# Four cross-attention layers in one kernel: new orders for the attention of layers one and two, two operations moved to GpSimd, and softmax sums from a column of ones in layer four

**Trace summary.** The page is one execution under the profiler, slowest core; times in us unless marked ns, Lnnn a source line. Parts: engine busy times, 40 slices in busy tenths (PEclk is TensorE's granted clock), DMA queues, the critical chain, the costliest instruction groups (busy, mean ns, idle before and its releaser), DMA issues. The chain is left out here.

```text
span 2338.4 us, 48266 instructions
## 1 busy us (share of the span) xinstructions
PE 2195.6 (94%) x18208; PEld 1807.5 (77%) x18208; DVE 1478.7 (63%) x2838; ACT 1317.5 (56%) x3812; POOL 676.4 (29%) x650
## 2 busy tenths in 40 slices
PE   6999979999888999999999999999999899999989
PEld 4666646777677888888888888888887786776678
DVE  5778753444464666656666766666666538999963
ACT  4777753555443554444445544444444549999953
POOL 4443310111170423030201503030101506677740
PEclk9999998999989999999999999999999999999999
DMA  4000010000011101010100101010000201000000
GB/s 131 16 15 11 2 55 1 2 2 2 2 37 50 36 26 37 1 46 1 31 16 10 34 13 37 1 37 1 1 1 1 109 19 39 2 2 2 2 10 28
DMA packets 33666, 50.62 MB, mean 22 GB/s; under 512 B 2592, under 2 KB 22048, under 8 KB 32416
## 3 DMA queue, kind: packets, MB, share of 16 engines
q1 hardware_dynamic: 33440, 47.53, 6.5%
HBM read 45.43 MB, written 2.10 MB: 20 GB/s over the span
## 5 line engine op out<-in xcount | busy, mean ns | idle before, releaser
L690 ACT ACTIVATE l_probs<-l_s_psum,l_neg_max 128x129 f32<-128x129 f32 x512 | 181.7, 368 | 266.5 <-DVE l_neg_max L753 266.5
L777 DVE TENSOR_TENSOR x<-x,l_o_psum 128x512 f32<-128x512 f32 x256 | 176.0, 687 | 188.8 <-PE l_o_psum L644 186.8
L2536 ACT ACTIVATE l_probs<-l_probs,l_neg_max 128x128 f32<-128x128 f32 x512 | 211.0, 535 | 0.0
L675 ACT ACTIVATE l_KT<-l_k_psum,cols 128x512 f32<-128x512 f32 x128 | 88.2, 689 | 197.4 <-PE l_k_psum L114 197.4
L1289 DVE TENSOR_REDUCE l_neg_max<-l_psum 128x2 f32<-128x512 f32 x256 | 164.5, 682 | 48.5 <-PE l_psum L1081 48.4
L522 POOL TENSOR_TENSOR l_head_w_high<-l_head_raw,one 128x768 fp32r<-128x768 f32 x30 | 44.5, 1483 | 516.5 <-PE l_o_psum L644 516.5
L2366 POOL TENSOR_TENSOR l_probs<-l_probs,l_mask_add 128x512 f32<-128x512 f32 x128 | 161.8, 1285 | 78.8 <-DVE l_probs L2594 78.8
L1220 ACT ACTIVATE l_PT<-l_psum 128x512 f32<-128x512 f32 x256 | 132.2, 602 | 56.3 <-PE l_psum L1109 53.6
L644 PE MATMUL l_o_psum<-l_head_w_high,l_context_low 128*128 128x256 f32 x512 | 155.3, 303 | 8.8 <-DVE l_context_low L758 8.8
L758 DVE SCALAR_TENSOR_TENSOR l_context_low<-l_c_psum,cols,l_context_high 128x512 fp32r<-128x512 f32 x128 | 95.8, 748 | 105.5 <-ACT l_context_high L682 104.7
L2536 ACT ACTIVATION_READ_ACCUMULATOR l_probs<-l_probs,l_neg_max 128x1 f32 x512 | 155.2, 336 | 0.0
(11 more groups left out here) (303 smaller groups left out, 6604.6 us busy)
## 6 DMA issues: line engine op xcount, KB each, us to landing
l_head_raw<-in_l_heads SPq DMA_DIRECT2D x32, 384.0 KB, 3.0
l_w<-in_l_w SPq DMA_DIRECT2D x4, 1024.0 KB, 10.0
l_ctx_in<-in_ctx_T SPq DMA_DIRECT2D x16, 256.0 KB, 5.4
l_value_raw<-in_l_values SPq DMA_DIRECT2D x8, 512.0 KB, 3.5
l_value_rows<-in_l_rows SPq DMA_DIRECT2D x8, 512.0 KB, 4.9
l_x_in<-in_x_T SPq DMA_DIRECT2D x16, 128.0 KB, 2.3
l_x_in<-in_ctx_T SPq DMA_DIRECT2D x16, 128.0 KB, 2.6
values<-in_l_w SPq DMA_DIRECT2D x2, 1024.0 KB, 5.9
```

Of the source, the lines that this page charges most:

```text
L690: last = act.activation(probs[:, i, :], scores[:, i // 2, i % 2, :], ACT.Exp, bias=neg_max[:, i:i + 1], scale=1.0, accum_out=den[:, i:i + 1])
L777: dve.tensor_tensor(out=x, in0=x, in1=o_bank[:, :], op=ALU.add).then_inc(o_free, 1)
L2536: last = act.activation(p, p, ACT.Exp, bias=neg_max[:, s % SCORES3, m:m + 1], scale=1.0, accum_out=den[:, u % 2, 4 * r + m:4 * r + m + 1])
```

**Old kernel.**

| What | Before |
|---|---|
| median of 3 runs | 2342.87 us |
| profiled execution, its own time | 2340.46 us |
| span of its trace | 2338.4 us |
| TensorE busy | 2195.6 us (94%) |
| VectorE busy | 1478.7 us (63%) |
| ScalarE busy | 1317.5 us (56%) |
| GpSimd busy | 676.4 us (29%) |
| granted TensorE clock, mean | 0.982 of full speed |

**Computes.**

```python
# first layer: channels as tokens' width, 128 wide, 256 tokens per sequence, head size 8
q = layer_norm(transpose(x + pos)); kv = layer_norm(transpose(ctx + pos))
Q, K, V = split(q @ Wq), split(kv @ Wk), split(kv @ Wv)
attn = einsum('bhqd,bhkd->bhqk', Q, K) / sqrt(DH)
y = merge(einsum('bhqk,bhkd->bhqd', softmax(attn), V)) @ Wo
r = y + q
out = transpose(gelu(layer_norm(r) @ W1 + b1) @ W2 + b2 + r)

# second layer: 128 queries from the first layer's result x, 256 keys: the context's 128 tokens
# (some masked) and x's own 128; head size 16
q = latents @ q_w + q_b
kv = concat([ctx, latents]) @ kv_w + kv_b
attn = softmax(where(mask, einsum(q, k) / DH, -inf))
out = gelu(rmsnorm(attn @ v @ out_w + out_b + latents) @ mlp_w1 + b1) @ mlp_w2 + b2 + latents

# third layer: two cross-attentions with head size 128, not touched

# fourth layer: self-attention, then cross-attention on the context, each 128 x 128, head size 16
scores = einsum('bhqd,bhkd->bhqk', q, k) / sqrt(HD)
scores = scores * mask - 10000.0 * (1.0 - mask)
ctx = einsum('bhqk,bhkd->bhqd', softmax(scores), v)
x = x + merge(ctx) @ w_o + b_o
```

**Change tried.** In the first layer every entry of the order table is new. Its rows are placed in pairs, two banks back to back. The cutting of the maxima into two parts goes from VectorE to GpSimd, with the same two operations; VectorE's maxima of a unit wait for GpSimd's parts of the unit two before. In the second layer every entry of the table is new and no operation changes. In the fourth layer the exponents drop their accumulated sums; column 16 of each head's 32-wide slot of V, which was zero, is set to one, and the reciprocal is taken from the product's column 16 in PSUM, inside the share step, in place of a step of its own ahead of it. The fourth layer's table is otherwise unchanged.

```diff
 AT0 = {
-    "place": (-6.09,),
+    "place": (-5.54,),
...
-    "round": (-2.48,),
-    "blocks": (-2.2,),
+    "round": (-2.2,),
+    "blocks": (-1.25,),
...
-    "rows": (0.62, 0.63, 0.68, 0.74, 0.77, 0.8, 0.84, 0.84,
-             0.86, 0.89, 1.02, 1.08, 1.17, 1.27, 1.3, 1.32),
-    "maximum": (0.55, 0.81, 0.84, 0.96, 0.99, 1.1, 1.19, 1.27,
-             1.29, 1.32, 1.37, 1.52, 1.52, 1.52, 1.52, 1.52),
-    "parts": (1.52,),
-    "neg_T": (1.38,),
-    "neg_T_a": (1.72,),
-    "score": (1.57, 1.75, 1.89, 2.16),
+    "rows": (-1.52, -1.5199, -1.37, -1.3699, -1.22, -1.2199, -1.19, -1.1899,
+             -1, -0.9999, -0.93, -0.9299, -0.82, -0.8199, -0.74, -0.7399),
+    "maximum": (-1.2, -1.08, -0.99, -0.96, -0.92, -0.85, -0.65, -0.65,
+             -0.46, -0.45, -0.45, -0.4, -0.38, -0.37, -0.34, -0.3),
+    "parts": (-1.21,),
+    "neg_T": (-0.64,),
+    "neg_T_a": (-0.15,),
+    "score": (-0.54, -0.22, 0.04, 0.16),
...
-    "context": (1.91, 2.38),
+    "context": (0.04, 0.33),
...
-    "renormed": (4.55,),
+    "renormed": (2.6,),
...
# GpSimd, first layer (VectorE had the same function before)
+            def neg_parts_of(u):
+                for i in range(12, 16):
+                    emptied(pool, "rows", u, i)
+                if u:
+                    filled(pool, "neg_T", u - 1)
+                by_group = neg_parts[:, :, :].rearrange("p q (g n) -> p q g n", g=4)
+                exact = neg_max[:, u % 2, :, :].rearrange("p q (g n) -> p q g n", g=4)
+                high = by_group[:, :, :, 0:4]
+                pool.tensor_copy(high, exact).then_inc(high_done, 1)
+                pool.wait_ge(high_done, u + 1)
+                pool.tensor_tensor(out=by_group[:, :, :, 4:8], in0=exact, in1=high, op=ALU.subtract).then_inc(parts_done, 1)
...
# VectorE, first layer, maximum(u, i)
+                if u >= 2 and i == 0:
+                    dve.wait_ge(parts_done, u - 1)
...
 AT1 = {
-    "x_T": (-4.74,),
-    "x_T_a": (-5.23,),
+    "x_T": (-6.21,),
+    "x_T_a": (-6.67,),
...
-    "rows": (-3.3, -2.91, -2.87, -2.6, -2.47, -2.4, -2.33, -2.33),
+    "rows": (-4.97, -4.95, -4.34, -4.25, -4, -4, -4, -4),
...
-    "score": (-1.98, -1.37),
+    "score": (-3.64, -2.99),
...
-    "normed": (2.15,),
+    "normed": (2.28,),
...
# ScalarE, fourth layer, exponents(u, r)
-                if u >= 2 and r == 0:
-                    act.wait_ge(rden_done, u - 1)
                 for m in range(4):
                     p = probs[:, s % SCORES3, m, :]
-                    last = act.activation(p, p, ACT.Exp, bias=neg_max[:, s % SCORES3, m:m + 1], scale=1.0,
-                                          accum_out=den[:, u % 2, 4 * r + m:4 * r + m + 1])
+                    last = act.activation(p, p, ACT.Exp, bias=neg_max[:, s % SCORES3, m:m + 1], scale=1.0)
...
# VectorE, fourth layer
+            dve.memset(V[:, :, :, 16:17], 1.0).then_inc(V_cleared, 1)
...
-            def reciprocal(u):
-                dve.wait_ge(exp_done, 4 * u + 4)
-                dve.reciprocal(rden[:, u % 2, :], den[:, u % 2, :]).then_inc(rden_done, 1)
-
             def share(u):
                 bank, full, free, k = work("untangle", u)
                 dve.wait_ge(full, k + 1)
-                dve.wait_ge(rden_done, u + 1)
+                slot = bank[:, :].rearrange("p (x t d) -> p x t d", x=8, t=2)
+                by_head = rden[:, :, :].rearrange("p (x t) n -> p x t n", x=8)
+                dve.reciprocal(by_head, slot[:, :, :, 16:17]).then_inc(rden_done, 1)
```

More of the change, by code:

```diff
@@ L819 @@
 AT0 = {
-    "place": (-6.09,),
[L821 to L827, removed]
-    "round": (-2.48,),
-    "blocks": (-2.2,),
-    "value": (0.5,),
-    "values": (0.54,),
-    "rows": (0.62, 0.63, 0.68, 0.74, 0.77, 0.8, 0.84, 0.84,
-             0.86, 0.89, 1.02, 1.08, 1.17, 1.27, 1.3, 1.32),
-    "maximum": (0.55, 0.81, 0.84, 0.96, 0.99, 1.1, 1.19, 1.27,
-             1.29, 1.32, 1.37, 1.52, 1.52, 1.52, 1.52, 1.52),
-    "parts": (1.52,),
-    "neg_T": (1.38,),
-    "neg_T_a": (1.72,),
-    "score": (1.57, 1.75, 1.89, 2.16),
-    "exponents": (1.85, 1.86, 1.88, 1.9, 1.94, 2.07, 2.07, 2.09,
-             2.18, 2.18, 2.24, 2.28, 2.43, 2.44, 2.45, 2.67),
-    "context": (1.91, 2.38),
[L843 to L854, removed]
-    "renormed": (4.55,),
-    "renormed_a": (4.76,),
+    "place": (-5.54,),
+    "stats": (-3.23,),
+    "root": (-3.86,),
+    "scaled": (-2.16,),
+    "normed": (-2.48,),
+    "normed_a": (-1.93,),
+    "project": (-1.75,),
+    "project_a": (-1.21,),
+    "round": (-2.2,),
+    "blocks": (-1.25,),
+    "value": (-1.61,),
+    "values": (-1.2,),
+    "rows": (-1.52, -1.5199, -1.37, -1.3699, -1.22, -1.2199, -1.19, -1.1899,
[6 more added lines that the diff above has]
+    "score": (-0.54, -0.22, 0.04, 0.16),
+    "exponents": (-0.03, 0.01, 0.02, 0.07, 0.09, 0.1, 0.11, 0.13, 0.21, 0.25, 0.28, 0.36, 0.59, 0.6, 0.63, 0.69),
+    "context": (0.04, 0.33),
+    "slots": (0.47, 0.89),
+    "untangle": (0.49, 0.79),
+    "share": (0.96, 1.3),
+    "context_T": (1.14,),
+    "turned_T": (1.4,),
+    "out": (1.19,),
+    "added": (1.65,),
+    "back": (1.38,),
+    "back_a": (1.9,),
+    "stats_b": (2.48,),
+    "root_b": (1.6,),
+    "scaled_b": (2.79,),
+    "renormed": (2.6,),
+    "renormed_a": (3.09,),
 }
@@ L1035, in root_b @@
                     .then_inc(rstd_b_done, 1)
-            order.run({"place": place, "root": root, "blocks": make_blocks, "round": round_blocks, "root_b": root_b})
+            order.run({"place": place, "root": root, "blocks": make_blocks, "round": round_blocks, "parts": neg_parts_of,
+                       "root_b": root_b})
             clear_stale(pool, c)
@@ L1290, in maximum @@
                                   ALU.max, negate=True).then_inc(free, 1)
[L1292 to L1303, removed]
             def share(u, qt):
@@ L1347, in scaled_b @@
                 last.then_inc(rn_done, 1)
-            order.run({"stats": stats_of, "values": values, "maximum": maximum, "parts": neg_parts_of,
+            order.run({"stats": stats_of, "values": values, "maximum": maximum,
                        "share": share, "added": added, "stats_b": stats_b_of,
@@ L1354 @@
 AT1 = {
-    "x_T": (-4.74,),
-    "x_T_a": (-5.23,),
[L1357 to L1364, removed]
-    "rows": (-3.3, -2.91, -2.87, -2.6, -2.47, -2.4, -2.33, -2.33),
[L1366 to L1369, removed]
-    "score": (-1.98, -1.37),
[L1371 to L1383, removed]
-    "normed": (2.15,),
+    "x_T": (-6.21,),
+    "x_T_a": (-6.67,),
+    "query": (-5.83,),
+    "query_a": (-6.17,),
+    "round_q": (-2.38,),
+    "key": (-5.53, -5.15),
+    "key_a": (-5.75, -5.49),
+    "round_k": (-1.83,),
+    "value": (-3.88,),
+    "values": (-6.46,),
+    "rows": (-4.97, -4.95, -4.34, -4.25, -4, -4, -4, -4),
+    "maximum": (-7.77, -7.66, -6.92, -6.86, -6.8, -6.8, -6.8, -6.8),
+    "parts": (-6.68,),
+    "neg_T": (-3.88,),
+    "neg_T_a": (-4.18,),
+    "score": (-3.64, -2.99),
+    "exponents": (-4.15, -4.11, -3.97, -3.97, -3.18, -3.18, -3.18, -3.18),
+    "context": (-2.79,),
+    "slots": (-3.17,),
+    "untangle": (-2.57,),
+    "share": (-5.18,),
+    "context_T": (-2.03,),
+    "turned_T": (-2.38,),
+    "out": (-1.12,),
+    "residual": (1.1,),
+    "added": (-3.85,),
+    "square": (-3.38,),
+    "root": (2.52,),
+    "scaled": (1.63,),
+    "normed": (2.28,),
     "normed_a": (1.84,),
@@ L2178 @@
     "untangle": (2.46,),
-    "reciprocal": (1.74,),
     "share": (2.37,),
@@ L2216, in order3 @@
         for stage in ("product", "mask", "maximum", "exponents", "turn", "turned", "score", "value", "values", "context",
-                      "slots", "untangle", "reciprocal", "share", "context_T", "turned_T", "out", "added"):
+                      "slots", "untangle", "share", "context_T", "turned_T", "out", "added"):
             add(stage, u, u)
@@ L2269, in attention3 @@
         neg_max = sb("neg_max", [P, SCORES3, 4])
-        den = sb("den", [P, 2, H])
-        rden = sb("rden", [P, 2, H])
+        rden = sb("rden", [P, H, 1])
         PT = sb("PT", [P, 2, 4, BANK])
@@ L2454, in context @@
             def context(u):
+                if u == 0:
+                    pe.wait_ge(V_cleared, 2)
                 emptied(pe, "value", u)
@@ L2627, in share @@
                 dve.wait_ge(full, k + 1)
-                dve.wait_ge(rden_done, u + 1)
+                slot = bank[:, :].rearrange("p (x t d) -> p x t d", x=8, t=2)
+                by_head = rden[:, :, :].rearrange("p (x t) n -> p x t n", x=8)
+                dve.reciprocal(by_head, slot[:, :, :, 16:17]).then_inc(rden_done, 1)
                 if u:
                     filled(dve, "context_T", u - 1)
[L2631 to L2634, removed]
+                dve.wait_ge(rden_done, u + 1)
+                dve.tensor_tensor(out=ctx_q[:, :].rearrange("p (t x d) -> p x t d", t=2, x=8), in0=slot[:, :, :, 0:16],
+                                  in1=by_head.to_broadcast([P, 8, 2, 16]), op=ALU.mult).then_inc(free, 1)
```

(2 more changed lines are left out.)

**Forecast.** With ScalarE relieved, TensorE and VectorE were taken to bind the fourth layer; TensorE's idle time was the room in all three layers. 2342.9 less 11 (fourth), 5 (first) and 4 (second) gave 2323 us, range 2297 to 2346.

**Effect.** Change in run time: -1.5%.

The changed kernel takes 2303.07 us (median of four runs, 2302.0 to 2303.93) against 2337.99 us for the kernel before beside it; the ratio is 0.9846, 95% interval 0.9807 to 0.9884. The profiled executions differ by 37.0 us of span, 2338.4 to 2301.4.

| Kernel | median us | start to first feed-forward | second layer's attention | fourth layer's attention |
|---|---|---|---|---|
| before | 2337.99 | 338.1 | 281.3 | 311.2 |
| after | 2303.07 | 330.1 | 253.9 | 307.8 |
| before, second layer's new table alone | 2314.51 | 338.5 | 257.7 | 311.1 |
| after, neighbouring banks on the same rows of TensorE | 2329.55 | 337.3 | 274.3 | 307.7 |
| before, second layer's rows in pairs, nothing else | 2357.32 | 338.5 | 301.6 | 311.1 |

A forecast was written before the change was run, and what follows sets the result against it.

The forecast's parts named there:

- The second layer, 4 us expected: Second layer's attention: TensorE idles about 15 us; the new order lengthens the emptying tail but shrinks waits inside, 4 us off.
- The first layer, 5 us expected: First layer: TensorE idles about 9 us; rows two banks at a time from neighbouring row groups may overlap better, 5 us off.
- The remark that moving the two operations: First layer: the two small operations on the parts leave VectorE, which is no limit at 32 of 40 us.
- The feared loss the other way: First layer: GpSimd rounds only after a unit's last maximum; if TensorE stands in all 16 units, 31 us more, 2358 us.
- The fourth layer, 11 us expected: Fourth layer's attention: dropping 512 reads frees at least 46 us of ScalarE; 11 of TensorE's some 16 idle us come off.

**Why the prediction was right in its range and wrong in its parts.**

The prediction was 2323 us, 20 us less than the 2342.87 known then, made of 11 us off the fourth layer, 5 off the first and 4 off the second. Measured are 2303.07 us against 2337.99, about 35 us off, inside the range of 2297 to 2346. The direction was right; the shares were not: 3.4, 8.0 and 27.4 us. That the range holds the result is owed to its width, and in part to luck: one term was too large by 8 us and another too small by 23. Of the chances the largest, 0.50, lay on a time within 1% of the kernel before; the change was faster by 1.5%, which had 0.41.

**Main cause.** The new orders put the row products of layers one and two (rounded scores by query, from which the row maxima are taken) side by side on TensorE. A row product uses 32 of its 128 rows. One bank of them alone held TensorE for 0.63 us, two adjacent banks on different row groups for 0.64 us together. Before the change 67 of the second layer's 128 banks stood alone among the rows; afterwards none does. With the new order kept, and only the row groups dealt out so that adjacent banks share the same 32 rows, the kernel took 2329.55 us instead of 2303.07: 26.5 of the 35 us are lost, and by the traces 20.4 in the second layer and 7.2 in the first. The Trainium skill, in "TensorEngine Tiling (Array Packing)", section "Key Properties", states that different tiles can execute their weight loads and matmuls in parallel; the 0.64 us for two banks agree.

**The second layer, 4 us expected.** This term was mis-sized: it measured 27.4 us in the full change, and with the second layer's new table alone the kernel gained 22 us. The step that failed was to take TensorE's idle time, 2.0 of 40 us, as what the order could give. TensorE's idle time did not fall at all over the stage (24.0 to 25.9 us). Waits inside it did shrink, as forecast: those of the score products for ScalarE's exponents from 11.0 to 0.6 us; but 15.2 us of standing, for which the trace names no cause, came ahead of the products with V. What fell was TensorE's busy time, from 257.3 to 228.0 us, because products that had run one by one ran together. The overlap had been considered for the first layer, but not for the second. Of the 27.4 us the row groups explain 20.4. With the row groups dealt the other way the stage was still 7.0 us shorter than before, again by busy time (249.6 against 257.3 us) and not by idle time; which products overlap there was not taken apart.

**The first layer, 5 us expected.** It gave 8.0, about half in TensorE's busy time (293.5 to 289.3 us) and half in its idle time. The reason named, pairs of banks on neighbouring row groups, is needed for it: with adjacent banks on the same rows 7.2 us of it went. The remark that moving the two operations that cut the maxima into parts from VectorE to GpSimd matters little, since VectorE is no limit, was wrong for the new order. With these back on VectorE, right behind the last maximum, and the new order kept, the kernel took 2317.57 us, 14.5 more. VectorE's cast then ran while GpSimd rounded the next blocks and took 1.25 us instead of about 0.2, with TensorE waiting. VectorE's busy share could not show that. In the old order the parts on VectorE had cost TensorE only 1.8 us of waits in 260; another place for them on VectorE in the new order was not tried. The feared loss the other way, TensorE standing while GpSimd rounds late, did not come: TensorE's matmuls waited for the rounding once, 2.1 us, before the change as after it. The parts take 0.46 us on GpSimd, and the matmuls waited 3.2 us in 260 for them, against 15.9 with the parts on VectorE.

**The fourth layer, 11 us expected.** The prediction had ScalarE shed its accumulator reads, TensorE and VectorE bind from there on, and 11 of some 16 us of TensorE's idle time come off. The first half held. Dropping the reads cut an exponent from 0.38 to 0.305 us, and ScalarE's busy time in the stage from 300.2 to 261.5 us: 38.7 against the 46 forecast, as exponents without reads start 0.305 us apart and not 0.29. TensorE's matmuls had waited 12.9 us for ScalarE and now wait 2.2. But the stage fell only from 311.2 to 307.8 us. The step that failed was to count the idle time that ScalarE gave up as gained. TensorE's waits for VectorE rose from 6.1 to 18.4 us, so its idle time, 24.9 us over the stage before the change, stayed at 24.0. VectorE, which the prediction had named as the next limit, had been busy for 90.6 of 100 us in the middle of the stage and went to 95.8. With one of its copies per unit given to ScalarE, TensorE's waits for VectorE fell to 9.7 us and its idle time to 18.4, and the stage became 2.3 us shorter, at a granted clock of 0.91 instead of 1.00 in its last 45 us. What holds the rest was not taken apart.

**The order must fit as a whole.** Pairing the second layer's rows by three numbers of the old table made the row products as short as the new table does (47.3 us of union against 44.8), and the kernel still became slower, 2357.32 us: other steps then waited for PSUM banks of the ring that goes round among them, TensorE's idle time rose by 20.5 us, and the granted clock fell to 0.71 and 0.72 in two windows of 20 us, at places of the stage where it had been full.

**What to carry to other kernels.**

A TensorE that is busy all the time need not be at its floor when its products use only 32 rows: look in the timeline at what one such product costs alone and beside a product on other rows, and place them next to each other. Then check the whole order, the ring of banks above all, since a pairing that is right by itself can put a wait in front of other steps. Before the time that a busy engine sheds is counted as gained, sum TensorE's waits by the engine that ends them and ask which engine is next: its waits may take their place. When an operation of VectorE or GpSimd on SBUF takes several times its usual time, see what the other engine does in that moment.

**What the runs showed of the hardware that was not expected.**

GpSimd held VectorE up. VectorE's cast of 128 x 32 took 0.18 us in the kernel before (mean of eleven from 80 to 280 us; when the one at 125.49 us began, GpSimd stood still). With the parts put back on VectorE in the new order it took 1.25 us (mean of eleven); the one at 128.09 us began during a rounding of 1.90 us on GpSimd and ended with it. The scaling with two tensors from SBUF took a mean of 346 ns before the change and 763 ns after, where one pair of them ran beside the rounding. The maxima read PSUM, and their mean did not move (682 to 684 ns from 80 to 280 us). The Trainium skill, in "SBUF — State Buffer", section "Who interferes with whom", states that a VectorE instruction in a two-port mode, or with two SBUF inputs against a GpSimd instruction that reads SBUF, contends for a shared pair of ports, and that the second to issue blocks until the first is done; the 129.34 and 129.31 us at which cast and rounding end agree. In which mode the cast ran no trace here shows.
